# A graph network kernel's tail: gates two blocks behind the copies, product, statistics, root and scaling later to match

### Which function is being tuned?

```
xi = concat(a_in, a_out) @ W_x2i + b_x2i ;  hh = h @ W_h2h        # 6250 x 512 each
i_i, i_n = split(xi) ;  h_i, h_n = split(hh)
input_gate = sigmoid(i_i + h_i) ;  new_gate = tanh(i_n + h_n)
h = new_gate + input_gate * (h - new_gate)
x = layernorm(x + h)                                              # over the 256 features
```

### What does the change do?

In ACT's list the gates stand two blocks behind the copies instead of one, the root two iterations later, the scaling fifteen blocks behind instead of thirteen. In DVE's list the product stands two blocks behind `whole` instead of one, the statistics three instead of two, the shift two iterations later. The lists of PE, POOL and SP are as they were.

```
-            for b in range(NB + BG + 6):
+            for b in range(NB + BG + 8):
                 if b < NB:
                     copy_turned(b)
-                if 1 <= b <= NB:
-                    open_gates(b - 1)
-                if b % BG == 3 and BG < b < NB + BG:
+                if 2 <= b <= NB + 1:
+                    open_gates(b - 2)
+                if b % BG == 5 and BG < b < NB + BG:
                     deviation(b // BG - 1)
-                if b >= BG + 6:
-                    scale(b - BG - 6)
+                if b >= BG + 8:
+                    scale(b - BG - 8)
...
-            for b in range(NB + 2):
+            for b in range(NB + 3):
                 if b < NB:
                     whole(b)
-                if 1 <= b <= NB:
-                    weigh(b - 1)
-                if b >= 2:
-                    count(b - 2)
-                if b % BG == 4 and b > BG:
+                if 2 <= b <= NB + 1:
+                    weigh(b - 2)
+                if b >= 3:
+                    count(b - 3)
+                if b % BG == 6 and b > BG:
                     shift(b // BG - 1)
             shift(NG - 1)
```

### Where does the old version spend its time?

One profiled execution on the slowest core, in us unless ns is written; L12 is line 12 of the kernel. 1 busy time (PEld: TensorE's weight loads), 2 busy tenths in 40 slices (PEclk: granted clock), 3 DMA queues, 4 the chain that ended last, 5 costly groups with the idle time before them and its releaser, 6 DMA issues.

```text
span 4200.1 us, 73024 instructions
## 1 busy us (share of the span) xinstructions
PE 3069.1 (73%) x12374; PEld 2299.6 (55%) x12375; DVE 2888.7 (69%) x7343; ACT 1790.1 (43%) x5460; POOL 3005.5 (72%) x3106
## 2 busy tenths in 40 slices
PE   6567777777777677666666666668888888888876
PEld 2255555555555565444554455547777767555532
DVE  8588888999989765555555555556666666565567
ACT  8366666666666423333333333322222222233335
POOL 7577777777777327777777777777777777776654
PEclk9789999999999888788778877889999999999999
DMA  3145554333333592222222222257888878665555
GB/s 107 56 103 109 109 110 106 102 102 103 103 102 102 155 285 102 102 103 102 103 102 102 102 102 103 102 181 244 251 241 248 245 244 247 186 184 169 173 161 201
DMA packets 386340, 614.91 MB, mean 146 GB/s; under 512 B 180498, under 2 KB 206844, under 8 KB 386044
## 3 DMA queue, kind: packets, MB, share of 16 engines
q0 software_dynamic: 133632, 366.51, 28.7%
q1 hardware_dynamic: 252668, 247.96, 19.5%
HBM read 421.83 MB, written 192.40 MB: 146 GB/s over the span
## 4 chain that ended last, share of the span: by engine, by line
PE 24%; issue 21%; POOL 16%; DMA 16%; DVE 11%; ACT 5%; DVEq 4%; ACTq 1%; POOLq 1%; SPq 1%
POOL rows_buf L527 13%; DMA edge_rows<-rows_buf,idx_out 8%; PE ps L946 5%; PE ps L886 4%; PE ps L956 4%; DMA msg<-edge_rows 3%; PE ps L975 3%; DMA rows_buf<-in_x,idx_stage 2%; DMA rows_buf<-x_rows,idx_stage 2%; POOL msg L478 2%; PE ps L871 2%; DVE msg L1335 2%; ACT rows_buf L660 2%; PE ps L820 1%; PE ps L822 1%
## 5 line engine op out<-in xcount | busy, mean ns | idle before, releaser
L527 POOL DMA_INDIRECT rows_buf<-x_rows,idx_stage x928 | 955.8, 1030 | 320.3 <-issue 230.6
L527 POOL DMA_INDIRECT rows_buf<-in_x,idx_stage x928 | 909.6, 980 | 315.5 <-issue 274.0
L561 POOL DMA_INDIRECT edge_rows<-rows_buf,idx_out x928 | 915.6, 987 | 301.6 <-issue 202.2
L820 PE MATMUL ps<-rows_buf,onehot_w 128*128 128x256 f32 x1856 | 578.6, 393 | 361.8 <-ACT onehot_w L634 160.6
L660 ACT ACTIVATE rows_buf<-ps,srt 128x257 f32<-128x257 f32 x928 | 399.5, 476 | 796.7 <-PE ps L886 526.3
L629 ACT ACTIVATE msg<-rows_buf,srt 128x64 f32<-128x64 f32 x2088 | 523.8, 334 | 396.8 <-DMA rows_buf<-in_x,idx_stage 393.5
L690 ACT ACTIVATE onehot_w<-onehot,srt 128x128 f32<-128x128 f32 x928 | 296.4, 390 | 827.8 <-DVE onehot L1451 800.4
L946 PE MATMUL ps<-rows_buf,onehot_w 128*128 128x257 f32 x1856 | 481.5, 405 | 197.8 <-ACT onehot_w L690 154.3
L820 PEld LDWEIGHTS ps<-rows_buf,onehot_w 128*128 128x128 f32 x1856 | 335.6, 190 | 491.0 <-issue 257.5
L886 PE MATMUL ps<-acc,onehot 128*128 x1856 | 578.5, 468 | 4.3 <-ACT rows_buf L660 4.3
L822 PE MATMUL ps<-msg,onehot 128*128 128x256 f32 x1856 | 554.8, 380 | 0.0
(11 more groups left out here) (245 smaller groups left out, 4173.4 us busy)
## 6 DMA issues: line engine op xcount, KB each, us to landing
msg<-edge_rows SPq DMA_DIRECT2D x232, 516.0 KB, 3.8
edge_rows<-prod SPq DMA_DIRECT2D x104, 258.0 KB, 7.9
gate_parts<-msg SPq DMA_DIRECT2D x49, 512.0 KB, 2.9
srt<-gate_parts SPq DMA_DIRECT2D x49, 512.0 KB, 6.0
rows_buf<-in_x,idx_stage POOLq DMA_INDIRECT x928
edge_rows<-rows_buf,idx_out POOLq DMA_INDIRECT x928
rows_buf<-x_rows,idx_stage POOLq DMA_INDIRECT x928
srt<-rec_list SPq DMA_DIRECT2D x464, 8.0 KB
```

The lines of the kernel that those rows point to most:

```text
L527: pool.indirect_dma_start(out=rows_buf[:, U * r + u, 0:width], out_offset=None, in_=table, in_offset=bass.IndirectOffsetOnAxis(ap=idx_stag ...
L561: pool.indirect_dma_start(out=rows_dram, out_offset=bass.IndirectOffsetOnAxis(ap=idx_out[:, r, u:u + 1], axis=0), in_=rows_buf[:, U * r + ...
L820: pe.matmul(bank[:, 0:D], onehot_w[:, r % 2, u, :], rows_buf[:, U * r + u, 0:D], start=u % 2 == 0, stop=False, skip_group_check=True)
```

### How fast was the old version?

| | |
|---|---|
| median of the runs | 4196.7 us |
| profiled execution, its own time | 4201.88 us |
| its span | 4200.1 us |
| mean granted clock of PE | 0.915 of full |
| the tail, 4044 to 4200 us: PE, DVE, ACT, POOL busy | 108.4, 112.9, 89.1, 69.2 us |

### Faster or slower?

The edit hardly moved the run time (-0.16%).

The changed kernel takes 4195.05 us (median of 20 runs, 4189.65 to 4206.87), the kernel before, in the same comparison, 4202.94 (20 runs, 4195.16 to 4211.84). The ratio of the two is 0.9984, with a 95% interval of 0.9976 to 0.9992: 3 to 10 us gained, where 3.6 were forecast. Single executions of one kernel lie up to 17 us apart, more than the change moves, so the traces have to say where the gain is. The profiled execution's span is 4191.3, 8.8 less than before.

A forecast was written before the change was run, and what follows sets the result against it. The tail was taken as bound by a ring of DVE, PE and ACT, with the output transfer just under it. Stretches of -2.6, +1.7, -3.1 and +0.4 made -3.6 us, from 4196.7 to 4193.1; range 4187.5 to 4200.5.

The forecast's parts named there:

- the four rows of the table: Stretches of the tail: blocks 0 to 21 52.4 us, three groups to 42 21.2 each, 42 to 48 13.6, rest 17.7.
- Part 1, the pace: ACT's gates one block further behind the copies: a free block of the tail takes 2.1 us, between 2.06 and 2.26.
- Rival D: Free stretches of the tail keep 2.26 us a block and stalls eat the rest: +0.1, 4196.8 us; chance 0.2.
- Part 2, the table gap: ACT's root two iterations later: DVE's idle gap before L1546, once a group, shrinks from 2.33 to 0.3 us.
- Rival C: DVE still waits 2.33 us behind ACT's root and the output is one block later: 8.4 slower, 4205.1 us; chance 0.05.
- Part 3, the output: SP's output transfer waits for later scaling, delaying the ring load behind it: each group pays back 1.2 us, DVE idles 4.9.
- Rival B: ACT's chain after the root does not set SP's output, still 6.5 us after S(k): -8.3, 4188.4 us; chance 0.07.
- The end: After the start of block 48's L1549, four scalings and a table load delay ACT's last root: +0.4 us.
- The signs: Tail waits: L1546 for PE from 26.2 to under 10 us, PE for L733 likewise, L1549 for DMA 15 to 20.
- rival A: PE falls to 1.2 GHz at each stall; a second slow block loses 1.7 us in four groups: 4199.9; chance 0.13.
- The table switch: ACT's two table switches around the root: 4.33 us between tanhs by trace; the skill's 2.66 each would add about 2.

### Why was the prediction right, and where it was off?

The forecast of -3.6 us within 0.2% stands: -4.2 and -3.4 in the tails of the two traces of the changed kernel, and -6.7 by the ratio, with an interval that holds it. Two things in its closeness are luck. The 1.6 us of slow sums in the trace of before stand in the forecast as in the measured difference. And the time of 4193.1, against 4195.05 measured, starts from a median of three runs that lay 6.2 us under the median of 20. The terms were off by small amounts that partly cancel: -0.8, -0.4, +0.3 and +0.4 us in the four rows of the table.

- *Part 1, the pace.* 2.1 us a block was forecast. Once the first blocks are through, DVE's L1549 come every 2.05, the lower bound. This term was slightly mis-sized: 17 blocks of it are 0.85 us. The aggregation and shift of a group, put at 1.6, took 1.87 (S7 to S14 is 16.21, S0 to S7 14.34), which gives back 0.2, and S17 to S21 took 14.0 instead of 14.2; together S0 to S21 came out 0.8 shorter. Rival D, that the pace stays at 2.26, is out.
- *Part 2, the table gap.* 0.3 forecast, 0.36 measured (4087.91). The kernels without table loads show that this is what pays for most of the later output. Rival C is out.
- *Part 3, the output.* 7.64 after S(k) forecast, 7.54 measured; to the next S 6.55 forecast, 6.44 measured; stalls of 4.9 forecast, 4.3 to 4.5 measured. Rival B, that ACT's chain does not set the output, is out, and moving the output or the scaling removes the stall.
- *The end.* +0.4 forecast, +0.8 measured.
- *The signs.* One of them did not come: PE's wait for the copy was to fall like DVE's wait for PE, from 29.2 us, and fell only to 23.4. The four idle times of 3.6 to 3.7 behind the stalls are 14.6 of it; the prediction had worked them out under rival A and not counted them here.
- *Rival A, the clock.* Its first half came true, in every group with a stall: behind each of the four PE's sums took 3.18 to 3.78 us, at a granted clock of 0.50 to 0.60 of full, that is at 1.2 GHz for most of their time. The timeline of PE in the changed kernel, two of the four:

```profile
4119.28 3.68 PE L1018 MATMUL ps<-m_in,prod 128*128 128x512 f32 x4 [3.58 <-ACT prod L733]
...
4123.01 1.88 PE L1018 MATMUL ps<-m_in,prod 128*128 128x512 f32 x4
...
4161.50 3.78 PE L1018 MATMUL ps<-m_in,prod 128*128 128x512 f32 x4 [3.74 <-ACT prod L733]
...
4165.50 2.73 PE L1018 MATMUL ps<-m_in,prod 128*128 128x512 f32 x4
```

The idle time is the 3.6 that was worked out. One slow block costs nothing, since DVE has the aggregation to do; where a large part of a second block was slow too, at 4165.50, DVE waited 0.59, and in the kernel without table loads that happened in all four groups. So the second slow block does decide, as the rival said, and here it was reached in part, once. This is the pattern of which the Trainium skill warns in "TensorE: Matmul & The Clock Gate", section "HAM oscillation — how this bites in real kernels"; here the trace agrees on the slow clock behind each wait for DMA (3.18 to 3.78 us instead of 1.88 to 1.98), and other work hides most of it.

- *The table switch.* The two tanhs around two switches are 4.33 us apart again (4125.11 to 4129.44). The 2.66 us a switch of the Trainium skill, "ScalarE: Activation LUTs", section "What ACT_TABLE_LOAD costs", in the place of each 1.28 would make that an estimated 7.1. That is 2.8 longer, not the 2 that the prediction says, and the trace does not show it.

What the prediction had not weighed is how far executions of one kernel scatter. It started from three runs within 1.6 us; 20 lie within 17. That S0 alone varies by 13 us between traces of kernels with the same loops before it is shown; that this is most of the 17 is likely, but not shown, and what in the edge loops causes it stays open.

### What carries over to other kernels?

A queue that issues loads and results in one order makes each load wait for the result ahead of it, and for the engine that makes that result; before delaying a stage, look for what stands behind its result in such a queue, even where today's stall is only half a microsecond. A second bound just under the first one turns most of a gain into a new wait: here DVE lost 17.6 us of waiting for PE and took on 15.4 of waiting for loads, and 17 us more of the tail (14 by the medians) were to be had by moving three lines. And where single runs scatter by more than the gain, measure from a landmark in the trace at which the change begins.

### What did the runs show of the hardware?

PE's clock after a wait depends on more than its length. Behind the idle times of 3.6 to 3.7 us of the changed kernel, and of 3.4 to 3.7 without table loads, the sums ran at a granted clock of 0.50 to 0.60 of full in all eight cases. With ACT's part alone the four idle times were 3.25, 3.38, 3.29 and 3.38 us, and the clock of the sums behind them was 1.00, 0.77, 0.62 and 0.54. Behind the gaps of 2.3 to 2.4 around the root the sums were slow in one of six in the kernel before and, wholly or in part, in three of six in the kernel before with the output moved; the others, with the same gap and the same work around them, stayed at 2.4 GHz.
